# Last fold of each convolution head: from accumulating TensorE products to an in-place add on GpSimd (POOL)

## The chip, the cores and the metric

The kernel runs on one core of one Trainium2 chip. The metric is the device time of one launch in microseconds (us), and a smaller number is better. The kernel before was run three times: 782.77, 784.35 and 785.36 us, median 784.35 us. Engines are called PE (TensorE), DVE (VectorE), ACT (ScalarE), POOL (GpSimd) and SP (SyncE).

## The reference, cut to what matters

Two gated layers are applied to x of shape (16, 128, 256), in float32. Each layer adds a mixer and a mixture of experts:

```
x = x + tanh(g_xattn[0]) * conv_mixer(layernorm(x), k, bias, ctx, ctx, 8 heads per group)
x = x + tanh(g_ffn[0])   * experts_top4(layernorm(x), ...)
x = x + tanh(g_xattn[1]) * masked_attention(layernorm(x), ctx, mask)
x = x + tanh(g_ffn[1])   * experts_top8(layernorm(x), ...)
```

The change touches only the first line. There, with the channels split into 16 groups (the kernel's 16 "heads", each with its own filter `k`) of 8 channels:

```
kv[b,h,i,j,:] = v[b,h,i,:] * x2[b,h,j,:]                 # 8 x 8 products of rows of length 256
y             = causal_convolution(kv, k[h]) + kv * skip
out[b,h,j,:]  = sum over i of y[b,h,i,j,:] * x1[b,h,i,:]  # i runs over 8: three halvings
```

The sum over i is what is folded here: it is taken as 8 to 4, 4 to 2 and 2 to 1. The third of these halvings is what the change moves.

## The kernel before, in words

The whole kernel is written by hand for the five queues. Each engine has its own function, its instructions run in the order written, and engines meet by semaphores (the dictionary `A` holds those of the convolution stage). The convolution stage is the first of the kernel: a plain loop over the 16 heads, unrolled, with two buffers for most tiles. Behind it stand the routing and the experts of the first layer, the attention, and the experts of the second layer. None of their code is changed.

A head h passes through the engines in this way. The 256 positions of a row lie on the partitions as two halves of 128 (`KB` = 2, index `lh`), and the free axis holds batch, i and j.

1. PE transposes the normalised rows (`transposes`, L877), ACT copies them out of PSUM (`v_copy`, L670).
2. DVE multiplies the lower half (`kv_low`, L1257, 128x1024) and POOL the upper half (`kv_high`, L498, 128x1024) to form `kv`.
3. PE convolves with the Toeplitz matrices (`conv`, L893): four results of 128x512 in banks 0 to 3, six products, which show as twelve records in the trace.
4. DVE multiplies each of the four by x1 out of PSUM into `prod` (`times_x1`, L1279).
5. First fold, 8 to 4: POOL for the lower half (in `folds`, L514, 128x512), DVE for the upper half (L1290, 128x512). The results are in `fold1`.
6. Second fold, 4 to 2: POOL for both halves (L521, 128x256 each), into `fold2`. Columns 0 to 127 of `fold2[:, lh]` hold the first of the two remaining terms and columns 128 to 255 the second.
7. Third fold and transpose together, on PE (`gather_i`): for each half, two products with the identity accumulate in bank 6 (L903). These are fp32 products of 128x128, and the trace shows 8 records a head for the four. Behind them one product with `same_b` (L907) sums the skip term in bank 7.
8. DVE forms `mixed` from banks 7 and 6 (`mix_out`, L1267 and L1270), POOL adds it to X (`add_mixed`, L507, 128x256).

The order on each queue, a head at a time, is what matters around the change. POOL: `kv_high(h)`, `folds(h-1)`, `add_mixed(h-2)`, and after heads 1, 3 and 5 `chunk_scales` (L528, L529), which waits for variances from ACT (L701). PE: `transposes(h+2)`, `conv(h+1)`, `gather_i(h)`. DVE: `kv_low(h+1)`, the first two of `times_x1(h)`, `mix_out(h-1)`, the last two of `times_x1(h)`, the fold L1290, `skip_rows(h+1)` (L1248), and from head 4 on statistics of the finished X (L1302). ACT's `v_rows` (L686) waits for `skip_rows`, and where a chunk's variances are due ACT computes its sums and L701 behind it.

`gather_i(h)` waits until both second folds of head h are counted in `A["f2"]`:

```
pe.wait_ge(A["f2"], 2 * h + 2)
wait(pe, A["mixed"], h)
```

Of the kernel before, what the change touches and what calls it, by code (L numbers as in the profile page):

```python
# [5 lines left out]
def bass_flamingo_gated_two_layers_kernel(  # L6
# [22 lines left out]
    ALU = mybir.AluOpType  # L29
# [5 lines left out]
    P = 128  # L35
# [35 lines left out]
    with ctx:  # L71
        def sb(name, shape, dt=fp32):
            return ctx.enter_context(nc.sbuf_tensor(name, shape, dt))
# [4 lines left out]
        def sems(prefix, names):  # L78
            return {n: sem(f"{prefix}_{n}") for n in names.split()}
# [12 lines left out]
        fold2 = sb("fold2", [P, KB, 256])  # L92
# [14 lines left out]
        ident = sb("ident", [P, P])  # L107
# [116 lines left out]
        bank = [ctx.enter_context(nc.psum_tensor(f"bank{i}", [P, 512], fp32)) for i in range(8)]  # L224
# [28 lines left out]
        A = sems("A", "tp vn skv tr vt kv0 kv1 y z fp fd f2 out mix mixed x")  # L253
# [15 lines left out]
        def wait(eng, s, n):  # L269

            if isinstance(n, int) and n <= 0:
                return
            eng.wait_ge(s, n)
# [26 lines left out]
        def experts_of(engine, v, pairs=1, units=2):  # L300

            _, values = nc.values_load_multi_w_load_instructions(  # L302
                tab_i[0:1, ds(units * v, units * pairs)], engines=(engine,), min_val=0, max_val=NE - 1,
                skip_runtime_bounds_check_because="the tile table's experts are clamped to NE - 1")
            return values
# [135 lines left out]
        def _(pool):  # L441
            g = nc.gpsimd
# [66 lines left out]
            def folds(h):  # L509

                pool.wait_ge(A["z"], 4 * h + 2)
                wait(pool, A["f2"], 2 * h - 1)
                z = prod[:, 0, :].rearrange("p (b i n) -> p b i n", b=NB, i=2)
                g.tensor_tensor(fold1[:, 0, :].rearrange("p (b n) -> p b n", b=NB), z[:, :, 0, :], z[:, :, 1, :],  # L514
                                ALU.add).then_inc(A["fp"], 1)
                for lh in range(KB):
                    pool.wait_ge(A["fd" if lh else "fp"], h + 1)
                    wait(pool, A["out"], h)

                    z = fold1[:, lh, :].rearrange("p (b a i j) -> p a i b j", b=NB, a=2, i=2)  # L520
                    g.tensor_tensor(fold2[:, lh, :].rearrange("p (i b j) -> p i b j", i=2, b=NB), z[:, 0, :, :, :],  # L521
                                    z[:, 1, :, :, :], ALU.add).then_inc(A["f2"], 1)

            def chunk_scales(c):

                of = slice(c * TPC, (c + 1) * TPC)
                pool.wait_ge(s_var, c + 1)
                chain(g.tensor_tensor(rstd[:, of], var_e[:, of], minus_half[:, :], ALU.pow))  # L528
                g.tensor_tensor(shift[:, of], less_mean[:, of], rstd[:, of], ALU.mult).then_inc(s_shift, 1)  # L529

            def stage_a(h, p):
                kv_high(h, p)
                if h >= 1:
                    folds(h - 1)
                if h >= 2:
                    add_mixed(h - 2, p)
                if h % 2 == 1 and h // 2 + 1 < NCH:
                    chunk_scales(h // 2 + 1)
            for h in range(NT):
                stage_a(h, h % 2)  # L540
            folds(NT - 1)
            for h in range(NT - 2, NT):
                add_mixed(h, h % 2)
# [325 lines left out]
        def _(pe):  # L869
            t_ = nc.tensor  # L870
# [25 lines left out]

            def gather_i(h, p):

                pe.wait_ge(A["f2"], 2 * h + 2)
                wait(pe, A["mixed"], h)  # L900
                for lh in range(KB):
                    for i in range(2):
                        t_.matmul(bank[6][:, lh * P:(lh + 1) * P],  # L903
                                  fold2[:, lh, i * P:(i + 1) * P],
                                  ident[:, :], start=(i == 0), stop=(i == 1))
                pe.wait_ge(A["skv"], h + 1)
                t_.matmul(bank[7][:, 0:D], same_b[:, :], skipv[:, p, :], start=True, stop=True).then_inc(A["out"], 1)  # L907

# [2 lines left out]
            def stage_a(h, p):  # L911

                if h + 2 < NT:
                    transposes(sA, A["vt"], h + 2, p, h + 1)
                if h + 1 < NT:
                    conv(h + 1, 1 - p)
                gather_i(h, p)
# [243 lines left out]
        def _(dve):  # L1161
# [101 lines left out]
            def mix_out(h, p):  # L1263

                dve.wait_ge(A["out"], h + 1)
                wait(dve, A["x"], h - 1)
                v.scalar_tensor_tensor(out=mixed[:, p, :], in0=bank[7][:, 0:D], scalar=tg[:, 0:1],  # L1267
                                       in1=rows[:, ds(h * D, D)], op0=ALU.mult, op1=ALU.mult).then_inc(A["mix"], 1)
                dve.wait_ge(A["mix"], h + 1)
                v.scalar_tensor_tensor(out=mixed[:, p, :], in0=bank[6][:, 0:D], scalar=tg[:, 0:1],  # L1270
                                       in1=mixed[:, p, :], op0=ALU.mult, op1=ALU.add).then_inc(A["mixed"], 1)

            def times_x1(h, p):

                for n in range(4):
                    lh, half = n // 2, n % 2
                    dve.wait_ge(A["y"], 4 * h + n + 1)
                    wait(dve, A["fd" if lh else "fp"], h)
                    v.tensor_tensor(  # L1279
                        prod[:, lh, half * 512:(half + 1) * 512].rearrange("p (n j) -> p n j", j=G),  # L1280
                        bank[n][:, :].rearrange("p (n j) -> p n j", j=G),
                        cols[:, lh, ds(h, 1), half * 64:(half + 1) * 64].rearrange("p a n -> p (a n)").unsqueeze(2)
                        .to_broadcast([P, 64, G]),
                        ALU.mult).then_inc(A["z"], 1)
                    if n == 1 and h >= 1:
                        mix_out(h - 1, 1 - p)
                dve.wait_ge(A["z"], 4 * h + 4)
                wait(dve, A["f2"], 2 * h)
                z = prod[:, 1, :].rearrange("p (b i n) -> p b i n", b=NB, i=2)
                v.tensor_tensor(fold1[:, 1, :].rearrange("p (b n) -> p b n", b=NB), z[:, :, 0, :], z[:, :, 1, :],  # L1290
                                ALU.add).then_inc(A["fd"], 1)

            def stage_a(h, p):
                if h + 1 < NT:
                    kv_low(h + 1, 1 - p)
                times_x1(h, p)
                if h + 1 < NT:
                    skip_rows(h + 1, 1 - p)
                if h >= 4:

                    dve.wait_ge(A["x"], h - 3)
                    v.bn_stats(stats[:, h - 4, :], X[:, (h - 4) * D:(h - 3) * D])  # L1302
# [375 lines left out]
```

## Time and profile before

| | |
|---|---|
| runs of before | 782.77, 784.35, 785.36 us |
| the profiled execution's own time | 784.06 us |
| its span, first to last instruction | 782.3 us |
| mean granted PE clock | 0.875 |
| busy share over the span | PE 76%, DVE 65%, POOL 65%, ACT 30% |
| convolution stage | about the first 134.7 us of the span |
| the 16 third folds on PE (L903) | 128 records, first start 24.7 us, last 131.9 us |
| the 32 second folds on POOL (L521) | first start 19.6 us, last 130.2 us |

The span is cut into stages with different limits, so the shares of the first rows are averages. The stage that the change touches is read by itself. The timeline lists instructions of an engine in order of time with their duration; a bracket behind a row gives how long the engine was idle before it and what ended that idle time.

### The profile page before, as it was taken

To read this page: it belongs to the slowest core of one execution; us is meant where nothing else is said; L and a number is where in the kernel's file an instruction comes from. 1 tells how busy PE (TensorE), PEld (TensorE's weight loads), DVE (VectorE), ACT (ScalarE), POOL (GpSimd) and SP (SyncE) were. 2 spreads that over 40 slices of the span, in tenths; PEclk is the share of its full clock that TensorE was granted. 3 is DMA by queue.
4 is the path that set the end of the run, shared out by engine and by line. 5 is a ranking of instruction groups with operands and counts; after the bars stand their busy time and mean duration, and the time that the engine had idled before them with its cause. 6 is when DMAs were issued, how large, how long until landed. Compare 5 with 4: busy or idle time off the path is not lost.

```text
span 782.3 us, 13801 instructions
## 1 busy us (share of the span) xinstructions
PE 595.2 (76%) x3032; PEld 470.6 (60%) x3033; DVE 507.6 (65%) x1525; ACT 235.7 (30%) x774; POOL 506.9 (65%) x497
## 2 busy tenths in 40 slices
PE   4989995863888778778773678526799999999930
PEld 2544553742667666667653466414799888888820
DVE  5899997496687887787852476367556555555112
ACT  4441110120433433433421355311343333332300
POOL 5889996042577777777764986202468888888750
PEclk9999998556799999999997588757699999999965
DMA  8990012552232322222326941842234444444438
GB/s 277 399 371 0 1 40 122 150 144 57 73 97 83 95 72 85 81 81 88 95 88 231 416 189 49 300 119 45 62 65 77 80 82 79 73 78 75 73 44 322
DMA packets 49522, 96.98 MB, mean 124 GB/s; under 512 B 16964, under 2 KB 38085, under 8 KB 47184
## 3 DMA queue, kind: packets, MB, share of 16 engines
q1 hardware_dynamic: 30256, 62.35, 22.9%
q0 software_dynamic: 19200, 34.21, 19.4%
q8 instruction: 14, 0.23, 0.1%
q14 instruction: 20, 0.16, 0.1%
q10 hardware_dynamic: 32, 0.02, 0.0%
HBM read 71.65 MB, written 32.01 MB: 133 GB/s over the span
## 4 chain that ended last, share of the span: by engine, by line
DVE 26%; PE 21%; issue 19%; POOL 13%; DMA 12%; DVEq 5%; ACT 3%; SPq 1%; POOLq 0%; ACTq 0%
DMA acc<-X,idx_y 5%; PE bank L1021 4%; DVEq L302 3%; DVE scratch L1533 2%; POOL acc L598 2%; POOL fold L514 2%; POOL X L582 2%; PE bank L1047 2%; DVE xn L1484 2%; POOL X L507 2%; DVE found L1487 2%; PE bank L991 2%; DMA X<-table,idx_x 2%; PE bank L1005 1%; DVE vT L1511 1%
## 5 line engine op out<-in xcount | busy, mean ns | idle before, releaser
L598 POOL DMA_INDIRECT acc<-X,idx_y x60 | 95.5, 1592 | 25.0 <-issue 13.8
L582 POOL DMA_INDIRECT scratch<-table,idx_x x80 | 83.6, 1045 | 41.3 <-issue 21.6
L595 POOL DMA_INDIRECT y_table<-scratch,idx_y x80 | 80.6, 1008 | 28.7 <-issue 15.9
L893 PE MATMUL bank<-scratch,toep 128*128 128x512 f32 x192 | 89.0, 611 | 4.9 <-POOL scratch L498 2.3
L1021 PE MATMUL bank<-wts,scratch 128*128 x480 | 85.6, 332 | 2.2 <-issue 1.6
L582 POOL DMA_INDIRECT X<-table,idx_x x60 | 62.8, 1047 | 34.5 <-DVE idx_x L1490 18.0
L1021 PEld LDWEIGHTS bank<-wts,scratch 128*128 128x128 f32 x480 | 78.1, 192 | 6.9 <-issue 6.8
L1030 PE MATMUL bank<-wts,scratch 128*128 x320 | 82.0, 385 | 0.0
L893 PEld LDWEIGHTS bank<-scratch,toep 128*128 128x128 f32 x192 | 35.0, 194 | 48.2 <-issue 34.2
L1030 PEld LDWEIGHTS bank<-wts,scratch 128*128 128x128 f32 x320 | 56.2, 194 | 5.6
L1047 PE MATMUL bank<-wts,scratch 96*128 x240 | 58.4, 388 | 0.2 <-issue 0.2
L996 PE MATMUL bank<-big,toep 128*128 x160 | 30.4, 317 | 34.5 <-DVE scratch L1492 19.9
L996 PEld LDWEIGHTS bank<-big,toep 128*128 128x128 f32 x160 | 23.0, 205 | 48.3 <-issue 48.2
L1533 DVE TENSOR_SCALAR X<-bank,X 128x256 f32<-128x256 f32 x60 | 26.3, 479 | 38.2 <-PE bank L1047 38.2
L785 ACT ACTIVATE vT<-fold 128x256 f32<-128x256 f32 x40 | 16.7, 417 | 106.4 <-DVE fold L1501 106.4
L1047 PEld LDWEIGHTS bank<-wts,scratch 96*128 96x128 f32 x240 | 44.5, 195 | 5.7 <-issue 0.4
L773 ACT ACTIVATE X<-X (+1 forms) x120 | 24.6, 205 | 70.1 <-DMA X<-table,idx_x 68.1
L1473 DVE TENSOR_SCALAR toep<-iota_f,base,starts 16x128 f32<-16x128 f32 x80 | 25.8, 372 | 26.6 <-issue 26.6
L1052 PE MATMUL bank<-wts,mixed 128*128 x160 | 42.5, 391 | 0.0
L991 PE MATMUL bank<-big,scratch 128*128 x240 | 35.9, 297 | 8.5 <-DVE scratch L1468 4.4
L991 PEld LDWEIGHTS bank<-big,scratch 128*128 128x128 f32 x240 | 34.5, 209 | 11.6 <-issue 10.3
L1279 DVE TENSOR_TENSOR prod<-bank,cols 128x512 f32<-128x512 f32 x64 | 40.8, 678 | 0.8 <-PE bank L893 0.8
(258 smaller groups left out, 1328.5 us busy)
## 6 DMA issues: line engine op xcount, KB each, us to landing
wts<-in_experts SPq DMA_DIRECT2D x4, 3072.0 KB, 20.2
wts<-in_experts SPq DMA_DIRECT2D x4, 2560.0 KB, 9.4
wts<-y_table SPq DMA_DIRECT2D x8, 1024.0 KB, 12.4
table<-big SPq DMA_DIRECT2D x8, 512.0 KB, 3.6
cols<-in_ctx_cols SPq DMA_DIRECT2D x4, 512.0 KB, 8.0
big<-in_ctx_rows SPq DMA_DIRECT2D x4, 512.0 KB, 8.7
wts<-rev SPq DMA_DIRECT2D x4, 512.0 KB, 9.5
acc<-no_row SPq DMA_DIRECT2D x1, 2048.0 KB
```

What stands on the lines that cost most here:

```text
L582: g.indirect_dma_start(out=xt[:, p, t, :], out_offset=None, in_=table[m], in_offset=bass.IndirectOffsetOnAxis(ap=idx_x[:, p, t:t + 1], axi ...
L595: g.indirect_dma_start(out=y_table, out_offset=to, in_=y[:, p, t, :], in_offset=None, bounds_check=end, oob_is_err=False).then_inc(s[f"sc{ ...
L598: g.indirect_dma_start(out=acc[t], out_offset=to, in_=y[:, p, t, :], in_offset=None, bounds_check=end, oob_is_err=False, compute_op=ALU.add)\
L893: mm = t_.matmul(bank[n][:, :], toep[:, p, (lh - k) * P:(lh - k + 1) * P], kv[:, p, k, half * 512:(half + 1) * 512], start=(k == 0), stop= ...
L991: mm = t_.matmul(bank[1][:, t * WT:(t + 1) * WT], marks_2[:, p, t, u, :], big[:, ds(e[n] * WT, WT)], start=(u == 0), stop=(u == 1))
L996: mm = t_.matmul(bank[1][:, t * WT:(t + 1) * WT], marks[:, p, t, :], big[:, ds(e[t] * WT, WT)], start=True, stop=True)
L1021: mm = t_.matmul(bank[2 + p][:, t * 2 * P:t * 2 * P + 2 * I], xT_2[:, p, t * KB + k, u, :], wts[:, ds(e[n] * width + k * 2 * I, 2 * I)], s ...
L1030: mm = t_.matmul(dst, xT[:, p, (t * KB + k) * P:(t * KB + k + 1) * P], wts[:, ds(e[t] * width + k * 2 * I, 2 * I)], start=False, stop=(k = ...
L1047: mm = t_.matmul(bank[6 + p][:, t * D:(t + 1) * D], hT_2[0:I, p, t, u, :], wts[0:I, ds(e[n] * width + 4 * I, D)], start=(u == 0), stop=(u ...
L1052: mm = t_.matmul(bank[6 + p][:, t * D:(t + 1) * D], hT[0:I, p, t, :], wts[0:I, ds(e[t] * width + 4 * I, D)], start=True, stop=True)
L1279: v.tensor_tensor(prod[:, lh, half * 512:(half + 1) * 512].rearrange("p (n j) -> p n j", j=G), bank[n][:, :].rearrange("p (n j) -> p n j", ...
L1533: last = v.tensor_scalar(y[:, p, t, :], bank[6 + p][:, t * D:(t + 1) * D], wt_rows[:, ds(2 * v_ + t, 1)], None, ALU.mult)
```

## The change

POOL adds columns 128 to 255 of each half of `fold2` onto columns 0 to 127, in place, behind each second fold. PE turns the remaining 128x128 block of each half with one transpose instead of two accumulating products with the identity. The semaphore `A["f2"]` now counts four operations a head instead of two, so its thresholds are doubled. In two places they say something else than before: DVE's fold L1290 of head h waits for the in-place adds of head h-1 too, and PE waits for the second in-place add. Each new add waits, on POOL itself, for the fold that it reads.

```
             def folds(h):
 
                 pool.wait_ge(A["z"], 4 * h + 2)
-                wait(pool, A["f2"], 2 * h - 1)
+                wait(pool, A["f2"], 4 * h - 3)
...
                     g.tensor_tensor(fold2[:, lh, :].rearrange("p (i b j) -> p i b j", i=2, b=NB), z[:, 0, :, :, :],
                                     z[:, 1, :, :, :], ALU.add).then_inc(A["f2"], 1)
+                    pool.wait_ge(A["f2"], 4 * h + 2 * lh + 1)
+                    g.tensor_tensor(fold2[:, lh, 0:P], fold2[:, lh, 0:P], fold2[:, lh, P:2 * P], ALU.add)\
+                        .then_inc(A["f2"], 1)
...
             def gather_i(h, p):
 
-                pe.wait_ge(A["f2"], 2 * h + 2)
+                pe.wait_ge(A["f2"], 4 * h + 4)
                 wait(pe, A["mixed"], h)
                 for lh in range(KB):
-                    for i in range(2):
-                        t_.matmul(bank[6][:, lh * P:(lh + 1) * P],
-                                  fold2[:, lh, i * P:(i + 1) * P],
-                                  ident[:, :], start=(i == 0), stop=(i == 1))
+                    t_.transpose(bank[6][:, lh * P:(lh + 1) * P], fold2[:, lh, 0:P], ident[:, :])
...
                 dve.wait_ge(A["z"], 4 * h + 4)
-                wait(dve, A["f2"], 2 * h)
+                wait(dve, A["f2"], 4 * h)
```

## Rows read from the trace of the kernel before

**Rows 1.** The page: busy time and share of the whole span.
```profile
PE 595.2 (76%) x3032; PEld 470.6 (60%) x3033; DVE 507.6 (65%) x1525; ACT 235.7 (30%) x774; POOL 506.9 (65%) x497
```

**Rows 2.** Windows: length, busy time of PE, PEld, DVE, ACT, POOL; PE clock, DMA.
```profile
40.00:60.00 20.00, 16.95 (x57) 8.26 (x55) 18.31 (x25) 8.02 (x30) 17.22 (x15) 1.00 0.85 342
...
80.00:100.00 20.00, 20.00 (x72) 10.64 (x71) 19.77 (x30) 3.81 (x9) 19.77 (x16) 1.00 0.00 1
```

**Rows 3.** Timeline of POOL, one head: start, duration, instruction; the first L521 also alone.
```profile
87.75 1.27 POOL L514 TENSOR_TENSOR fold<-prod 128x512 f32<-128x512 f32 x1
89.10 1.05 POOL L521 TENSOR_TENSOR fold<-fold 128x256 f32<-128x256 f32 x1
...
89.10 1.91 POOL L521 TENSOR_TENSOR fold<-fold 128x256 f32<-128x256 f32 x2
90.98 1.71 POOL L507 TENSOR_TENSOR X<-X,mixed 128x256 f32<-128x256 f32 x1
92.64 1.95 POOL L498 TENSOR_TENSOR scratch<-vT,cols 128x1024 f32<-128x1024 f32 x1
```

**Rows 4.** Timeline of DVE, the same head and the next.
```profile
88.74 0.83 DVE L1290 TENSOR_TENSOR fold<-prod 128x512 f32<-128x512 f32 x1
89.50 0.94 DVE L1248 SCALAR_TENSOR_TENSOR skipv<-xn,skc,big 128x256 f32<-128x256 f32 x1
...
90.69 1.40 DVE L1257 TENSOR_TENSOR scratch<-vT,cols 128x1024 f32<-128x1024 f32 x1
...
93.30 0.48 DVE L1267 SCALAR_TENSOR_TENSOR mixed<-bank,tg,big 128x256 f32<-128x256 f32 x1
...
95.53 0.84 DVE L1290 TENSOR_TENSOR fold<-prod 128x512 f32<-128x512 f32 x1
```

**Rows 5.** Single lines of code: count, duration in ns (min/median/max), shape.
```profile
L521 POOL TENSOR_TENSOR fold<-fold x32: 717/900/1698, 19.6 to 130.2; 128x256 f32<-128x256 f32 x32
...
L1290 DVE TENSOR_TENSOR fold<-prod x16: 691/882/1884, 20.3 to 129.4; 128x512 f32<-128x512 f32 x16
...
L1257 DVE TENSOR_TENSOR scratch<-vT,cols x16: 1226/1405/2967, 10.8 to 117.9; 128x1024 f32<-128x1024 f32 x16
...
L529 POOL TENSOR_TENSOR shift<-less_mean,rstd x3: 201/201/202, 25.8 to 58.2; 128x4 f32<-128x4 f32 x3
...
L877 PE MATMUL bank<-ident,xn x32: 272/273/445, 9.6 to 113.6; 128*128 128x128 f32 x32
```

**Rows 6.** Timeline of PE, the same head.
```profile
91.77 1.05 PE L903 MATMUL bank<-ident,fold 128*128 128x128 f32 x8
92.66 0.60 PE L907 MATMUL bank<-skipv,same_b 128*128 128x256 f32 x2
...
93.31 5.40 PE L893 MATMUL bank<-scratch,toep 128*128 128x512 f32 x12
```

**Rows 7.** Timeline of POOL where it is idle; the bracket: idle before, and releaser.
```profile
24.63 1.04 POOL L528 TENSOR_TENSOR rstd<-var_e,minus_half 128x4 f32<-128x4 f32 x1 [2.68 <-ACT var_e L701]
...
40.55 1.02 POOL L528 TENSOR_TENSOR rstd<-var_e,minus_half 128x4 f32<-128x4 f32 x1 [1.01 <-ACT var_e L701]
...
69.72 0.90 POOL L521 TENSOR_TENSOR fold<-fold 128x256 f32<-128x256 f32 x1 [0.63 <-DVE fold L1290]
```

**Rows 8.** Timeline of all engines, the last two heads of the convolution stage.
```profile
123.09 1.92 POOL L521 TENSOR_TENSOR fold<-fold 128x256 f32<-128x256 f32 x2
...
127.21 0.48 DVE L1267 SCALAR_TENSOR_TENSOR mixed<-bank,tg,big 128x256 f32<-128x256 f32 x1 [1.26 <-PE bank L907]
...
130.22 0.72 POOL L521 TENSOR_TENSOR fold<-fold 128x256 f32<-128x256 f32 x1 [2.12 <-DVE fold L1290]
...
130.99 1.16 PE L903 MATMUL bank<-ident,fold 128*128 128x128 f32 x8 [3.81 <-POOL fold L521]
...
132.89 0.48 DVE L1267 SCALAR_TENSOR_TENSOR mixed<-bank,tg,big 128x256 f32<-128x256 f32 x1 [2.42 <-PE bank L907]
...
134.73 1.40 DVE L1173 BATCH_NORM_STATS2 stats<-X 128x6 f32<-128x256 f32 x4 [0.83 <-POOL X L507]
```

## The prediction

> **What bounds the kernel now.** I read the page first. Over the whole span no engine is full [rows 1], but the change lies in the first 134.7 us alone, so I cut that stage into windows. Between 80 and 100 us PE, DVE and POOL are all busy practically without a hole, at the full granted clock (1.00, which is 2.4 GHz) [rows 2]. Three engines tied is no answer to the question which of them sets the pace, so the timelines of one head come next. A head takes 6.79 us (fold L1290 at 88.74 and again at 95.53 [rows 4]; I call the period 6.80).
>
> PE: from the first L903 record to the next L893 it is 93.31 - 91.77 = 1.54 us, the rest of the period, 5.25 us, is the convolution [rows 6]. PE is truly loaded.
>
> POOL: L514, two L521, L507 and L498 follow each other without a gap [rows 3], but some of them last longer than they need to. A second fold takes 0.72 us where nothing is in its way [rows 5]; here the two take 1.05 and about 0.90 us (1.91 from the first start to the last end), and L507, of the same 256 columns, takes 1.71 [rows 3]. That is a loss of 0.33 + 0.18 + 0.99 = 1.50 us a head. The reason is seen when DVE's timeline is laid beside it. L1290 ends at 89.57 and the first L521 at 90.15, 0.58 later. L1248 ends at 90.44, 0.29 us after that, and the second L521 at 91.01, 0.57 after L1248. L1257 ends at 92.09, 1.08 after that, and L507 at 92.69, 0.60 later [rows 3, 4]. The two engines take turns: a POOL instruction and a DVE instruction that reads both inputs from SBUF never finish together. DVE's L1267, which reads one input from PSUM, lies in the middle of L498 and neither is held: 0.48 and 1.95 us [rows 3, 4]. So POOL and those three DVE instructions form one chain that fills the head, and it ties with PE.
>
> **The change, part by part.** Durations are from the profiled execution, 784.06 us.
>
> PE: the eight records of L903 take 92.66 - 91.77 = 0.89 us, 0.11 each [rows 6]. A transpose of a 128x128 block is one record: L877 has 32 for 16 heads of two [rows 5]. So 6 of 8 records go, 0.67 us a head, and PE's work falls from about 6.8 to 6.1 us. This is worth something only where PE's end is waited for.
>
> POOL: two adds of 128 columns. The trace has none. 256 columns take 0.72 us [rows 5], 512 take 1.27 unobstructed [rows 3], so 0.27 less for 128 columns fewer: 0.45 us each, an estimate by this line. The bounds are 0.20 (L529, 4 columns [rows 5]) and 0.72. I take 0.45, since the two nearest rows lie on it. Each add also waits for its own engine's fold; such a wait is in the trace between L514, which ends at 89.02, and L521 at 89.10: 0.08 us [rows 3]. Instructions without it start some 0.04 before the end of the one before, so the follower keeps its distance. Without contention the change adds 2 x (0.45 + 0.08) = 1.06 us a head to POOL. Behind the waits stand `add_mixed` and `kv_high`, and behind `kv_high` the convolution of the next head but one.
>
> Then the turns are dealt anew. Let T be the end of the second add of a head. PE starts the transposes at once, since it is now waiting: in the last head, where it waited too, L521 ended at 130.94 and L1267 started at 132.89, 1.95 later [rows 8]; less 6 records of 0.11 it is 1.3. So DVE's L1267 starts at T+1.3, and L1290 follows 95.53 - 93.30 = 2.23 later [rows 4], at T+3.5. On POOL, L507 now meets no L1257 and ends at T+0.7, L498 at T+2.6, L514 at T+3.85. L1290 reaches the same place before L514's end as now (0.3 us), so the first L521 again takes 1.05 and ends at T+4.95, and L1248 ends at T+5.25. The first add, ready at T+5.03, has to let it pass and needs about 0.30 behind it (0.45 less the 0.15 that a held instruction saves: 0.57 instead of 0.72): T+5.55. Then the second L521 and L1257 come at the same moment. If L521 is first, it ends at T+6.25, L1257 takes its 1.1 while POOL's add waits for its semaphore and behind it: T+7.35, and the add ends at T+7.65. If L1257 is first: T+6.65, T+7.22, and the add at T+7.75. I take 7.65: the period grows by 0.85. POOL's loss falls from 1.50 to 1.3.
>
> Is another cycle longer? The new term in DVE's wait (L1290 for the adds of the head before) ends at T, 3.5 us before L1290: no cost. The cycle over PE, DVE and back (T to L1290's end at T+4.4, second fold, add) would be 5.6. PE has 6.1. kv's upper half is there at T+2.6, and the convolution that starts at about T+0.9 needs it 1.7 later; it ends near T+6.4, before the next T+7.65. So POOL is the bound and PE's 0.67 is given away in each inner head.
>
> The heads in which POOL is idle pay less. Head 0 has 2.68 us of idle before L528 and pays nothing; heads 2 and 4 have 1.01 (the row at 40.55 stands for both) in a wait for L701, which follows L1248, and L1248 keeps its distance to L514 of 1.75 [rows 3, 4, 7]: their 0.85 is hidden. Head 6 has 0.63 before its second L521 [rows 7], which hides one add: it pays 0.35. Heads 1, 3, 5 and 7 to 13, ten of them, pay 0.85 each, 8.5 us. Head 14 has no L1257 behind it. From its L514's start it is 1.35 to the first L521, 1.05 for that, 0.60 to the end of the held add, 0.68 for the second L521 and 0.53 for the second add, 4.21 us; now the folds end 3.25 after that start (87.75 to 91.0 [rows 3]). It pays 0.96.
>
> The last head is the one place where PE's saving counts. From 125.01, the end of the folds of head 14, to L1267 at 127.21 it took 2.20, as PE was still convolving; now 1.3. From L1267 to the last L521's end it is 3.73 as before. Then the second add, 0.53 (the first lies in the 2.12 us of idle). From there to the end of the stage it is less by 0.67 [rows 8]. Sum: -0.9 + 0.53 - 0.67 = -1.0.
>
> Total: 8.5 + 0.35 + 0.96 - 1.0 = 8.8 us. What follows is not changed, starts when X is complete, and is moved by this as a whole. 784.06 + 8.8 = 792.9; the median of the three runs is 0.3 above the profiled one, so 793.2.
>
> The Trainium skill (SBUF — State Buffer, section "Who interferes with whom") says that a DVE instruction with two SBUF inputs contends with a GpSimd instruction that reads SBUF, and that who issues first keeps the shared pair for its whole instruction. The trace agrees in its turns (0.57 to 0.60 us behind each DVE end). By the strict rule POOL's loss would not shrink with the new order, so the period would be 6.80 + 1.06 = 7.86 and the sum about 2.3 us more, 795.5; by the rows it is the 793.2 above.
>
> **The rivals.**
> (a) *PE was the true bound.* For it: PE has no hole in 20 us and is relieved by 0.67 us in each of about 15 heads, 10 us: 774. It needs POOL's loss of 1.50 to shrink by 1.06 + 0.67, which is more than all of it. With a loss of zero POOL's period would be 6.80 - 1.50 + 1.06 = 6.36, and ten heads would give -4.4, less 1: about 779. That decides only if DVE's three instructions, 2 us of exclusive time a head, slip into POOL's gaps, which are 0.08 each.
> (b) *The adds are hidden.* A 128-column add near 0.20 us and a loss down by 0.8 would cost nothing: 784 to 785. Against it: POOL has no idle time between heads 7 and 13.
> (c) *A worse deal of turns.* The adds are two more places at which DVE gets in front. If the loss grows by 0.5 instead of falling, or the add takes 0.6, the period is 8.2 and the sum about 14: 799.
> (d) *The clock falls.* PE will be idle for some 1.5 us of each 7.65. Between 40 and 60 us it was busy 16.95 of 20 and was granted 1.00 [rows 2], so I doubt it. A stretch of 40 us at 1.2 GHz would take 12 us a head in place of 7.65, two heads fewer: +16, 809.
>
> **How the numbers follow.** Forecast 0.75, (a) 0.05, (b) 0.05, (c) 0.12, (d) 0.03. An add of 0.20 us would lower the sum by about 5, one of 0.72 would raise it by about 6; the line through the two rows makes both ends unlikely, and the range 788.5 to 798.5 takes in most of that, the other order of turns and the start of (c). A difference of 0.3%, 2.4 us, is what can be told from none. Slower: forecast, (c), (d) and most of what lies between, 0.90; same 0.05; faster 0.05.
>
> **What would show it.** Right: two more POOL instructions a head at about 0.45 us (one held to about 0.5, the one behind L1257 to about 1.3); the period at 7.65; L507 down to 0.72; L903 with 32 records; PE idle before them in each head, ended by POOL's add; the stage's last statistics at 143.5 instead of 134.7; everything behind it as before. Wrong: a period under 7.2 or over 8.1; L507 still at 1.7; granted clock below 1.00 before 130 us; or a change behind the stage.

## The result and the profile after

The changed kernel took 793.86 us (median of 4 runs, 792.68 to 795.01), the kernel before 784.5 us (median of 4, 782.77 to 785.36). The ratio is 1.0117, with a 95% interval of 1.0100 to 1.0134: slower by 7.8 to 10.5 us. The profiled execution has a span of 793.3 us and took 795.01 us, the longest of the four.

The page after, busy time of each engine and share of the span, against [rows 1]:

```profile
PE 584.6 (74%) x2936; PEld 455.9 (57%) x2937; DVE 509.4 (64%) x1525; ACT 236.2 (30%) x774; POOL 521.7 (66%) x529
```

PE has lost 96 records (128 of L903 went, 32 transposes came) and 10.6 us of busy time, POOL has gained 32 instructions and 14.8 us. The kernel followed POOL, not PE. Where it did so is seen in the windows (length, busy time of PE, PEld, DVE, ACT, POOL, then PE's granted clock), the answer to [rows 2]:

```profile
40.00:60.00 20.00, 14.69 (x45) 6.95 (x45) 16.78 (x24) 9.71 (x35) 19.27 (x20) 1.00 0.86 344
80.00:100.00 20.00, 15.59 (x48) 7.18 (x47) 17.20 (x27) 3.81 (x9) 19.37 (x20) 1.00 0.00 1
```

The tie of three is broken: PE is busy for 15.59 of 20 us and DVE for 17.20, POOL is still full (19.37). The granted clock stayed at 1.00, and so it did over the whole of the first 130 us.

POOL's timeline of one head and the start of the next, the answer to [rows 3]; L524 is the new add:

```profile
85.44 1.28 POOL L514 TENSOR_TENSOR fold<-prod 128x512 f32<-128x512 f32 x1
86.80 1.05 POOL L521 TENSOR_TENSOR fold<-fold 128x256 f32<-128x256 f32 x1
87.93 0.52 POOL L524 TENSOR_TENSOR fold<-fold 128x128 f32<-128x128 f32 x1
88.41 1.76 POOL L521 TENSOR_TENSOR fold<-fold 128x256 f32<-128x256 f32 x1
90.25 0.45 POOL L524 TENSOR_TENSOR fold<-fold 128x128 f32<-128x128 f32 x1
90.66 0.73 POOL L507 TENSOR_TENSOR X<-X,mixed 128x256 f32<-128x256 f32 x1
91.34 1.95 POOL L498 TENSOR_TENSOR scratch<-vT,cols 128x1024 f32<-128x1024 f32 x1
93.25 1.26 POOL L514 TENSOR_TENSOR fold<-prod 128x512 f32<-128x512 f32 x1
```

From one L514 to the next it is 93.25 - 85.44 = 7.81 us; over heads 7 to 14 the mean is (132.24 - 77.64) / 7 = 7.80, where it was 6.80. The add takes 0.45 us when free and 0.52 when it has to let a DVE instruction pass (it is held). L507, 1.71 before, is down to 0.73, and the second L521 has taken over its wait: 1.76.

DVE's timeline of the same stretch, the answer to [rows 4], shows why:

```profile
86.10 1.17 DVE L1290 TENSOR_TENSOR fold<-prod 128x512 f32<-128x512 f32 x1
87.19 0.94 DVE L1248 SCALAR_TENSOR_TENSOR skipv<-xn,skc,big 128x256 f32<-128x256 f32 x1
...
88.39 1.20 DVE L1257 TENSOR_TENSOR scratch<-vT,cols 128x1024 f32<-128x1024 f32 x1
...
91.67 0.48 DVE L1267 SCALAR_TENSOR_TENSOR mixed<-bank,tg,big 128x256 f32<-128x256 f32 x1 [0.87 <-PE bank L907]
```

L1257 starts at 88.39 in the trace, the second L521 at 88.41, and L1257 went first: it ends at 89.59, and L521 at 90.17, 0.58 us behind it. The bracket on L1267 is new in the inner heads: DVE now stands idle for 0.87 us a head, waiting for PE, which waits for the add. PE's timeline, the answer to [rows 6]:

```profile
90.76 0.44 PE L905 MATMUL bank<-ident,fold 128*128 128x128 f32 x2 [1.48 <-POOL fold L524]
91.03 0.60 PE L907 MATMUL bank<-skipv,same_b 128*128 128x256 f32 x2
91.47 0.38 PE L880 MATMUL bank<-ident,xn 128*128 128x128 f32 x2
91.69 5.40 PE L896 MATMUL bank<-scratch,toep 128*128 128x512 f32 x12
```

From the first transpose to the convolution it is 91.69 - 90.76 = 0.93 us, 1.54 before: PE's saving is there, 0.61 us, and stands behind 1.48 us of idle.

The end of the stage, the answer to [rows 8]:

```profile
141.72 0.69 PE L905 MATMUL bank<-ident,fold 128*128 128x128 f32 x2 [4.35 <-POOL fold L524]
...
142.20 1.06 PE L907 MATMUL bank<-skipv,same_b 128*128 128x256 f32 x2
143.30 0.48 DVE L1267 SCALAR_TENSOR_TENSOR mixed<-bank,tg,big 128x256 f32<-128x256 f32 x1 [2.62 <-PE bank L907]
...
145.13 1.40 DVE L1173 BATCH_NORM_STATS2 stats<-X 128x6 f32<-128x256 f32 x4 [0.83 <-POOL X L507]
```

The last statistics start at 145.13 instead of 134.73, 10.4 us later. From there to the end of the span it is 648.2 us, 647.6 before. So nearly the whole difference arises in the convolution stage.

### The profile page after: what moved, and what is told of

Its sections match the earlier page's. It is cut to its first block, busy times and chain, and to the rows that moved or that the text cites. A ratio compares the mean times of both kernels' runs of the same rounds, so it can differ in the third digit from the quotient of the medians.

```text
span 793.3 us, 13641 instructions
## 1 busy us (share of the span) xinstructions
PE 584.6 (74%) x2936; PEld 455.9 (57%) x2937; DVE 509.4 (64%) x1525; ACT 236.2 (30%) x774; POOL 521.7 (66%) x529
## 4 chain that ended last, share of the span: by engine, by line
DVE 24%; PE 22%; issue 17%; POOL 16%; DMA 13%; DVEq 5%; ACT 2%; SPq 1%; POOLq 0%; ACTq 0%
DMA acc<-X,idx_y 6%; PE bank L1021 4%; POOL fold L521 4%; DVEq L302 3%; DVE scratch L1533 2%; POOL fold L514 2%; PE bank L1047 2%; DVE xn L1484 2%; DVE found L1487 2%; DMA X<-table,idx_x 2%; POOL X L585 2%; PE bank L991 2%; PE bank L1030 2%; POOL acc L601 2%; PE bank L896 2%
## 5 line engine op out<-in xcount | busy, mean ns | idle before, releaser
L1047 PE MATMUL bank<-wts,scratch 96*128 x240 | 56.7, 379 | 0.2 <-issue 0.2
L991 PEld LDWEIGHTS bank<-big,scratch 128*128 128x128 f32 x240 | 34.5, 209 | 11.8 <-issue 10.6
```

What stands on the lines that cost most here:

```text
L991: mm = t_.matmul(bank[1][:, t * WT:(t + 1) * WT], marks_2[:, p, t, u, :], big[:, ds(e[n] * WT, WT)], start=(u == 0), stop=(u == 1))
L1047: mm = t_.matmul(bank[6 + p][:, t * D:(t + 1) * D], hT_2[0:I, p, t, u, :], wts[0:I, ds(e[n] * width + 4 * I, D)], start=(u == 0), stop=(u ...
```

## The experiments

The stage's end is the start of the last four statistics of X (134.73 before, 145.13 after), the period is the distance between two L514 in heads 7 to 14. Where a kernel computes something else, the routing behind the stage sees other values and the experts get another amount of work, so the whole time can't be compared; the stage can, as none of its instructions depends on data. This holds for the first kernel; the second also computes something else, but has the changed kernel's instruction counts on DVE and POOL (1525 and 529) and 647.5 us behind the stage.

One interval of the stage scatters: from the first L514 to the second it is 9.52 us before, 10.01 in the changed kernel and 9.66 to 12.12 in the others, and the load for which ACT waits there (L710) landed between 16.00 and 17.47 us. So the stage's end compares two kernels to 1 or 2 us only, and the period is the firmer measure. The first four kernels were run beside runs of before with a median of 784.93 us, the last four beside others with 784.31 us.

**PE's part alone.** The kernel before, with

```
-                    for i in range(2):
-                        t_.matmul(bank[6][:, lh * P:(lh + 1) * P],
-                                  fold2[:, lh, i * P:(i + 1) * P],
-                                  ident[:, :], start=(i == 0), stop=(i == 1))
+                    t_.transpose(bank[6][:, lh * P:(lh + 1) * P], fold2[:, lh, 0:P], ident[:, :])
```

> PE's part of the change alone: gather_i takes one transpose a half, and POOL adds nothing, so the second of the two remaining terms is left out of the sum (part of the computation is missing). Theory (POOL and the three DVE instructions that read both inputs from SBUF form one chain that sets the period; PE's saving is given away): the period of the inner heads stays 6.80 us, PE gets about 0.65 us of idle in each, and only the last head is shorter, by 0.67 us: 783.8 us, between 782.5 and 785. Rival (PE is the bound of the kernel before): ten to fifteen heads of 0.67 us less, 774 to 778 us, period about 6.15.

Measured: 792.04 us, ratio 1.0089 (1.0066 to 1.0112). The number expected (782.5 to 785) was missed, for the reason given above, which I had not seen beforehand: the page has 2984 PE records, where 96 fewer than 3032 would be 2936, and 1553 on DVE instead of 1525, so 28 instructions of DVE and 48 records of PE more behind the stage. The stage answers the question. POOL's timeline and PE's:

```profile
88.83 1.26 POOL L514 TENSOR_TENSOR fold<-prod 128x512 f32<-128x512 f32 x1
90.17 1.92 POOL L521 TENSOR_TENSOR fold<-fold 128x256 f32<-128x256 f32 x2
92.05 1.71 POOL L507 TENSOR_TENSOR X<-X,mixed 128x256 f32<-128x256 f32 x1
93.72 1.95 POOL L498 TENSOR_TENSOR scratch<-vT,cols 128x1024 f32<-128x1024 f32 x1
```

```profile
92.74 0.38 PE L902 MATMUL bank<-ident,fold 128*128 128x128 f32 x2
92.95 0.60 PE L904 MATMUL bank<-skipv,same_b 128*128 128x256 f32 x2
93.39 0.38 PE L877 MATMUL bank<-ident,xn 128*128 128x128 f32 x2
```

POOL's head is the same to the hundredth: period 6.80. The stage ended at 134.59, 0.14 us earlier than before. From L902 to L877 it is 0.65 us where it needed 1.32 (91.77 to 93.09 before), so PE's relief is real and bought nothing in heads 7 to 14, where POOL is full. Elsewhere it bought something: heads 4 and 6, in which POOL had 0.63 us of idle before the second L521, are 0.31 and 0.32 us shorter (9.10 and 6.80), and from the last L514 to the end of the stage it is 7.51 us instead of 8.70, as the transposes of head 14 count too and not those of the last head alone. The stage's end hides this behind the first interval, which was 1.63 us longer (11.15). The rival (PE as the bound) would have had a period near 6.15 and ended the stage near 125.

**POOL's part alone.** The changed kernel, with PE's four products back in place of the two transposes (the inverse of the edit above).

> POOL's part of the change alone: the adds of the changed kernel are made, PE still takes all four products, so the second term is added twice. Theory: PE's 6.8 us lie inside POOL's period of 7.80, which stays, and only the end gets the 0.67 us of PE back that the changed kernel saved there: 794.5 us, between 793.5 and 796.5. Rival (PE's saving pays for a part of the adds in every head, and the true price of the adds is higher than the 9.4 us seen): about 10 us more than the changed kernel, 803 us.

Measured: 796.58 us, just above the range given, ratio 1.0159 (1.0133 to 1.0184); period 7.74, stage end 147.33. The rival's 803 is out, and the period is even 0.06 shorter than that of the changed kernel. The turns fell otherwise here. POOL, and DVE's L1260, the line that answers to L1257:

```profile
87.14 0.72 POOL L521 TENSOR_TENSOR fold<-fold 128x256 f32<-128x256 f32 x1
87.94 0.79 POOL L524 TENSOR_TENSOR fold<-fold 128x128 f32<-128x128 f32 x1
88.69 0.90 POOL L521 TENSOR_TENSOR fold<-fold 128x256 f32<-128x256 f32 x1
89.67 1.32 POOL L524 TENSOR_TENSOR fold<-fold 128x128 f32<-128x128 f32 x1
...
89.27 1.41 DVE L1260 TENSOR_TENSOR scratch<-vT,cols 128x1024 f32<-128x1024 f32 x1
```

The second L521 went ahead of L1260 (and the first one ahead of DVE's fold), and it is the second add that is held. POOL's loss is 0.34 + 0.18 + 0.87 = 1.39 us. Heads 2 and 4 are the exception to "inside POOL's period": they took 9.63 us, 0.53 more than in the changed kernel. The stage is 2.2 us longer, not 0.7, and 2.12 of this lies behind the last L514; the differences before it nearly cancel. In the last head PE was at the lower clock:

```profile
142.52 2.08 PE L906 MATMUL bank<-ident,fold 128*128 128x128 f32 x8 [4.35 <-POOL fold L524]
...
144.39 1.06 PE L910 MATMUL bank<-skipv,same_b 128*128 128x256 f32 x2
```

The same eight records took 1.16 us before [rows 8]. From L906 at 142.52 to L1270, the line that answers to L1267, at 145.49 it is 2.97 us, 1.39 more than with two transposes, twice the 0.67 expected, since the records run at half the speed. The other 0.73 had been left out of my expectation: head 14's products delay `mix_out` of that head too, and behind it the last fold.

**One add for both halves.** The changed kernel, with the thresholds of `f2` set for three operations a head, and one add behind both second folds:

```
-                    pool.wait_ge(A["f2"], 4 * h + 2 * lh + 1)
-                    g.tensor_tensor(fold2[:, lh, 0:P], fold2[:, lh, 0:P], fold2[:, lh, P:2 * P], ALU.add)\
-                        .then_inc(A["f2"], 1)
+                pool.wait_ge(A["f2"], 3 * h + 2)
+                g.tensor_tensor(fold2[:, :, 0:P], fold2[:, :, 0:P], fold2[:, :, P:2 * P], ALU.add)\
+                    .then_inc(A["f2"], 1)
```

> The changed kernel with both halves' last fold in one POOL instruction of 2 x 128 columns behind both second folds, instead of two of 128. Theory: POOL's own work a head becomes 0.72 + 0.08 instead of 2 x (0.45 + 0.08), 0.26 us less, DVE's three instructions still take about 1.45 us of it: period 7.54, 3 us less than the changed kernel, 791 us (789.5 to 792). Rival (the price is in the number of places where DVE gets in front of POOL, one place less now): the loss falls too, period 7.2 and 787 us.

Measured: 791.88 us, ratio 1.0093 (1.0071 to 1.0115); period 7.48, stage end 142.35, 2.8 us earlier than with two adds; the time lies inside the range given. The price follows POOL's own work, and DVE's turns go on costing about the same: the period fell by 0.32, of which 0.26 is POOL's own work.

```profile
84.47 1.26 POOL L514 TENSOR_TENSOR fold<-prod 128x512 f32<-128x512 f32 x1
85.80 1.92 POOL L521 TENSOR_TENSOR fold<-fold 128x256 f32<-128x256 f32 x2
87.80 1.59 POOL L524 TENSOR_TENSOR fold<-fold 128x256 f32<-128x256 f32 x1
89.35 0.72 POOL L507 TENSOR_TENSOR X<-X,mixed 128x256 f32<-128x256 f32 x1
```

Free, these would be 0.72 each: the two L521 lose about 0.5 together, the add 0.87, about 1.4 in all. L1257 (start at 87.39) is again the one that the last of the three waits for.

**One half only.** The changed kernel, with POOL's add and PE's transpose for `lh == 0` alone and the two products kept for `lh == 1`.

> Only the lower half's last fold is added by POOL (one add a head), the upper half keeps its two products on PE. Theory: POOL's work grows by 0.53 us a head and the loss stays: period 7.3, about half of the way, 789.3 us (788 to 790.5), PE with 0.8 us of idle a head. Rival (PE's relief matters, and the tie is met in the middle): 784 to 786 us.

Measured: 787.96 us, ratio 1.0040 (1.0024 to 1.0055), just below the range given; period 7.27, stage end 139.08. One add costs 0.47 us of period, half of the 1.00 that two cost.

**DVE's instruction taken out of the turns.** The next four kernels have the same edit: `kv_low` (L1257) reads its first operand from the PSUM bank of the transposes instead of from ACT's copy.

```
                 v.tensor_tensor(
                     kv[:, p, 0, :].rearrange("p (b i j) -> p b i j", b=NB, i=G),
-                    vT[:, p, 0, :].rearrange("p (b i) -> p b i", i=G)...
+                    bank[4 + p][:, 0:P].rearrange("p (b i) -> p b i", i=G)...
...
             def transposes(s, free, t, p, n_free):
...
                 wait(pe, free, n_free)
+                wait(pe, A["kv0"], n_free)
```

The second part makes PE wait for `kv_low` before it writes the bank again.

On the kernel before:

> The kernel before, with one operand of DVE's kv_low (L1257) read from the PSUM bank that holds the transposed rows instead of from its copy in SBUF, so that this instruction reads only one input from SBUF (the transposes wait for it before they write the bank again). Theory (an instruction that reads both inputs from SBUF takes turns with POOL, one that reads PSUM does not): L507 and the other POOL instructions no longer wait for it, POOL's loss falls from 1.50 to about 0.5 us a head and POOL gets about 0.8 us of idle; but PE (6.7) and DVE (6.6) are now the bound, period 6.65 to 6.75, 782.5 to 784.5 us. Rival (the loss on POOL is not from that instruction): L507 stays at 1.7 and nothing moves.

Measured: 783.07 us, ratio 0.9981 (0.9966 to 0.9997), period 6.78 from head 8 on.

```profile
87.48 0.72 POOL L521 TENSOR_TENSOR fold<-fold 128x256 f32<-128x256 f32 x1
89.47 0.90 POOL L521 TENSOR_TENSOR fold<-fold 128x256 f32<-128x256 f32 x1 [1.27 <-DVE fold L1291]
90.33 0.73 POOL L507 TENSOR_TENSOR X<-X,mixed 128x256 f32<-128x256 f32 x1
```

L507 is at 0.73, where it was 1.71: its wait was for L1257 and for nothing else. POOL now has 1.27 us of idle a head, more than the 0.8 expected, since its loss fell to 0.18 (the second L521) and not to 0.5. The period hardly moved, because PE is full (20.00 of 20 us between 80 and 100 us, as before). The tie was a real one, and the added wait opened no hole on PE.

On the changed kernel:

> The changed kernel with the same edit of kv_low. Theory: the second L521 falls from 1.76 to about 0.75 us, POOL's period from 7.80 to about 6.8, where it ties with DVE: 784 us, 10 us less than the changed kernel and no slower than the kernel before, as the adds then stand in time that DVE's instruction had taken. Rival (the adds cost PE and DVE a longer way round, not POOL's time): it stays above 790 us.

Measured: 782.98 us, ratio 0.9987 (0.9972 to 1.0002), period 6.75. The same two adds that cost 9.4 us now cost nothing (783.07 without them), since the 1.05 us a head that L1257 took from POOL are free for them.

```profile
89.93 0.52 POOL L524 TENSOR_TENSOR fold<-fold 128x128 f32<-128x128 f32 x1
90.41 0.73 POOL L521 TENSOR_TENSOR fold<-fold 128x256 f32<-128x256 f32 x1
91.21 0.45 POOL L524 TENSOR_TENSOR fold<-fold 128x128 f32<-128x128 f32 x1
```

The second L521 is down from 1.76 to 0.73.

With one add a head and the edit:

> The kernel with one add a head (lower half by POOL, upper half by PE's two products) and the same edit of kv_low. Theory: POOL 6.25, PE 6.45, DVE 6.6 us a head: period 6.6, 781 to 783.5 us, a little below the kernel before. Rival (without relief of DVE nothing goes below 6.8): 784 to 785 us.

Measured: 779.03 us (six runs, 778.42 to 779.80), ratio 0.9941 (0.9922 to 0.9960), below the range given; period 6.34 from head 10 on (6.37 over heads 7 to 14), stage end 131.71. The busy times in the window of the page that was read before:

```profile
80.00:100.00 20.00, 19.95 (x66) 9.96 (x65) 19.78 (x32) 3.87 (x9) 19.46 (x19) 1.00 0.01 1
```

All three engines are full again, at 6.34 to 6.46 us a head. This is the fastest of the kernels, 5.3 us below the runs of before that stand beside it. In the profiled executions 3.0 us of that lie in the stage (134.73 to 131.71). Behind the stage, where nothing was changed, it took 645.0 us against 647.6, and no run shows why.

With one add for both halves and the edit:

> The kernel with both halves' last fold in one POOL instruction of 2 x 128 columns and the same edit of kv_low. Theory: POOL 6.45, PE 6.1, DVE 6.6 to 6.9 us a head: period 6.6 to 6.8, 781 to 784.5 us. Rival (one long add behind both folds holds up gather_i and with it DVE's mix_out): 786 us or more.

Measured: 781.76 us, ratio 0.9967 (0.9953 to 0.9982), period 6.61, inside the range given.

## Why the prediction came out as it did

Forecast were 793.2 us and slower; measured are 793.86 us. The direction, the bound and most terms held, but several terms of the sum were off in size, in both directions. The stage grew by 10.4 us in the profiled execution, where the sum said 8.8, so it is in part luck that the total came within 0.7 us of the median.

- *What bounds the kernel.* Held. PE's part alone left the period at 6.80; the edit to L1257 showed that PE stands right behind.
- *The price of an add.* 0.45 us by the line through two rows; the trace has 0.452 at least and 0.457 in the median. Two adds with their waits, 1.06 us, held.
- *The new deal of turns.* This step failed. I let the second L521 go ahead of L1257, so that the loss would fall from 1.50 to 1.3 and the period be 7.65. L1257 went first, L521 took 1.76, and the loss is 0.33 + 0.07 + 1.04 = 1.44 us: nearly all that it was. The period is 7.80, between the 7.75 of the order that I had put second and the 7.86 of the strict rule. The order alone was not the error: in the kernel with the adds alone the second L521 did go first, and its period is 7.74, not 7.65. What I had too small is the loss, 1.3 forecast and 1.39 us measured in the order that I had assumed (there the first L521 had gone ahead of DVE's fold as well). The seven intervals of heads 7 to 13 cost 1.00 each, not 0.85, those of heads 1, 3 and 5 0.93: 1.3 us more than forecast. The Trainium skill (SBUF — State Buffer, "Who interferes with whom") says that a DVE instruction with two SBUF inputs contends with GpSimd's reads, and that the order of issue decides who blocks. The trace agrees with that order: L1257 starts 0.02 us before the second L521 and goes first, and in the kernel with the adds alone L521 starts 0.58 us before L1260 and goes first.
- *The heads with idle POOL.* Heads 2 and 4 were to pay nothing and gave back 0.32 us each: their 1.01 us of idle before L528 [rows 7] are gone, and with them a further 0.27 before L498 in head 2, and in head 4 the 0.63 before its second L521, which head 6 had too. Head 6 paid 0.67, not 0.35: its 0.63 us of idle had come with a first L521 that nobody held (0.72), so that its interval was only 0.32 longer than the others (7.12), and no more than that could be hidden. Head 0 paid 0.49, and its first L514 came 0.16 later, where I had nothing. ACT's L710 (L713 in the changed kernel) there waited for the load of X until 16.82 instead of 16.00, and the load came at another time in each of the runs. In the kernel with the adds alone it waited until 16.08, and head 1's L514 started at 27.86, against 27.81 before: so the adds cost head 0 nearly nothing, and the rest is most likely scatter between executions.
- *The last two heads.* -0.08 forecast (0.96 - 1.04), -0.09 measured, but two errors of about 0.35 us cancel in it, which is luck. From the end of head 14's add (136.45) to L1267 (137.41) it is 0.96 us, not 1.3: the 1.95 from which I had taken this was read in the last head, where the clock was already falling. And in the last head the transposes found PE at the lower clock: 1.58 us from L905 to L1267, only 0.32 less than the 1.90 before, where the sum had 0.67.
- *Everything behind the stage.* Unchanged as said: 648.2 against 647.6 us.
- *The rivals.* (a) is refuted by PE's part alone, (b) by the period, (d) by the windows: 15.59 of 20 us busy kept the clock at 1.00. (c), a period of 8.2, did not occur; the period came out above 7.65, but only by 0.15 us.

That the total grew by less (9.4 us by the medians) than the stage (10.4) is scatter: the profiled execution is the longest of its four, and the interval of the ratio spans 2.7 us.

## What to carry to other kernels

Where several engines are all full, ask of each how long its instructions take against their free duration: POOL's 1.50 us of held time a head was more than the work that was to be shifted. Work moved from one engine of a tie to another cost nearly its full price here (1.00 us of period for 1.06 us of work), whatever it freed. Take away the contention first (here one operand read from PSUM) and then move only as much work as levels the engines: with the contention gone, no add gave 783.1 us, one add of the two 779.0, and two 783.0.

## What the runs showed of the hardware

The loss of POOL to DVE's instructions with two SBUF inputs depends little on their order. It was 1.50 us a head before, 1.44 after, 1.39 with the adds alone and 1.38 with one add for both halves, though most of the waiting fell on L507, on the second L521 and on the add in turn. What changed it was to make one of them read PSUM: L1257's edited form took 1.20 us and held nobody up.

The lower clock came at the stage's end in each kernel, but at another place in it. In the kernel before it was still 1.00 up to 132.0 us, so the last eight records of L903 ran at the full clock (0.99 us from the first to the start of L907) and only L907 was slower (0.87 us instead of 0.60). In the changed kernel it fell between 139 and 140 us, while PE was idle, so the last transposes ran at the lower of the two levels, and so did the products of the kernel with the adds alone: 2.08 us for the same eight records against 1.16.

```profile
141.00:145.00 4.00, 1.54 (x4) 0.82 (x4) 0.97 (x2) 0.00 (x0) 1.89 (x4) 0.50 0.00 0
```

This window of the changed kernel holds the last head's transposes, at a granted clock of 0.50, which is 1.2 GHz. From the first transpose to L1267 it is 0.91 us one head earlier (136.50 to 137.41) and 1.58 here. In the kernel before the same way took 1.53 us one head earlier (125.68 to 127.21) and 1.90 in the last. So the change's saving in the last head was 0.32 us instead of 0.62.

The length of the idle time does not tell which case one gets. With one half added and L1257 reading PSUM, PE had been idle for 3.81 us, as before, and the four records of the other half's products took 1.06 us, where they took 0.61 in an inner head. With one add for both halves and the same edit it had been idle for 4.61 us, and the two transposes still took 0.44 us, as at the full clock. What sets the moment of the fall no run here isolates.
